# Attention scores of an adaLN block: fp32r products of two parts on half the rows of TensorE, in place of bf16 products of six

### What does this kernel compute?

```python
mod = (silu(c) @ wmod).reshape(2, 6, 1, -1)          # sa, ca, ga, sb, cb, gb
h = layernorm(x) * (1 + ca) + sa
q = rope(h @ Wq)                                      # [B, 16, T, 16]
k = repeat(rope(h @ Wk), 4); v = repeat(h @ Wv, 4)    # 4 key heads
scores = q @ k.T / sqrt(16)
scores = where(causal, -inf, scores + slopes * minimum(pos_k - pos_q, 0))
x = x + ga * ((softmax(scores) @ v) @ Wo)
h = layernorm(x) * (1 + cb) + sb
x = x + gb * top2_of_8_experts(h)                     # silu(h @ down) @ up, weighted by the router
```

### What does the change do?

Queries and keys are split into two parts, high and low, kept as fp32 numbers and declared float32r (a one-pass fp32 product). A head's contraction is now 56 rows: 8 of features and three pairs of parts (high-high, high-low, low-high) of 16. Two query heads stand beside each other in the stack, in rows 0 to 55 and rows 64 to 119, with the keys in both. A slot issues its products in pairs, one from each half of the rows, into two banks, and both heads' maxima are taken by one reduction (20 per group in place of 22; the upper tiles' second part is joined by a minimum). Successive units alternate between the two halves. The causal masks are products of 64 rows in two pieces (128 and 64 columns of a head's tile). Projections of queries and keys come out already turned, so the 144 transposes of parts are gone; the low part is made by GpSimd, which also splits the maxima now. The loops over groups are unrolled, `weigh` stands two steps behind its units, no longer one, in most steps, and most transposes of the output go to a slot's bank.

```diff
-FEATURE_ROW = 32
+MASKED = -1e30
+ROW = 64
+FEATURES = 8
+MAX_ROW = 6
 MAX_PARTS = 2
-Q_PARTS = (0, 0, 0, 1, 1, 2)
-K_PARTS = (0, 1, 2, 0, 1, 0)
-MASKED = -1e30
-KEY_ROW = P - KV_HEADS * HD
+FIRST_PART, LOW_PART, THIRD_PART, ROWS = 8, 24, 40, 56
...
 SLOTS = []
 for _t in range(TT):
-    _per = {0: 4, 1: 4, 2: 2, 3: 2}.get(_t, 1)
-    SLOTS += [(_t, _h, _per) for _h in range(0, GROUP, _per)]
+    _keys = (_t + 1) * P
+    if _t < 2:
+        SLOTS.append((_t, (0, 1), 0, _keys))
+    else:
+        SLOTS += [(_t, (_s,), 0, min(512, _keys)) for _s in range(2)]
+        if 512 < _keys <= 768:
+            SLOTS.append((_t, (0, 1), 512, _keys))
+        elif _keys > 768:
+            SLOTS += [(_t, (_s,), 512, _keys) for _s in range(2)]
...
+        q_parts = nc.dram_tensor("q_parts", [B, HEADS, 2, HD, T], F32, kind="Internal").ap()
+        k_parts = nc.dram_tensor("k_parts", [NG, 2, HD, T], F32, kind="Internal").ap()
...
+        k_stack = [sb(f"k_stack{i}", [P, T], F32R) for i in range(NBUF)]
+        q_stack = [sb(f"q_stack{i}", [P, 2, T], F32R) for i in range(NBUF)]
+        neg_max = sb("neg_max", [P, 2, TT, GROUP])
         max_parts = sb("max_parts", [P, TT, GROUP, MAX_PARTS], BF16)
-        max_rows = sb("max_rows", [MAX_PARTS * GROUP, T], BF16)
-        o_t = sb("o_t", [P, 512])
...
+            def load(n, done, cols=slice(0, T)):
+                b, g = n // KV_HEADS, n % KV_HEADS
+                qs, ks = q_stack[n % NBUF], k_stack[n % NBUF]
+                for r in range(2):
+                    heads = slice(g * GROUP + 2 * r, g * GROUP + 2 * r + 2)
+                    both = slice(ROW * r + FIRST_PART, ROW * r + THIRD_PART)
+                    third = slice(ROW * r + THIRD_PART, ROW * r + ROWS)
+                    sp.dma_start(qs[both, :, cols].bitcast(F32),
+                                 q_parts[b, heads, :, :, cols].rearrange("s a d t -> (a d) s t")).then_inc(done, 16)
+                    sp.dma_start(qs[third, :, cols].bitcast(F32),
+                                 q_parts[b, heads, 0, :, cols].rearrange("s d t -> d s t")).then_inc(done, 16)
+                    first = slice(ROW * r + FIRST_PART, ROW * r + LOW_PART)
+                    both = slice(ROW * r + LOW_PART, ROW * r + ROWS)
+                    sp.dma_start(ks[first, cols].bitcast(F32), k_parts[n, 0, :, cols]).then_inc(done, 16)
+                    sp.dma_start(ks[both, cols].bitcast(F32), k_parts[n, :, :, cols].rearrange("a d t -> (a d) t")
+                                 ).then_inc(done, 16)
...
             def project(q):
+                cols = batch_and_cols(q)[1]
                 pe.wait_ge(h_ready, q * DC + DC)
+                for j in range(3):
+                    if q > 0:
+                        pe.wait_ge(rope_read, 3 * (q - 1) + j + 1)
+                    for c in range(DC):
+                        mm = nc.tensor.matmul(unit_ps[:, j, :], wqkv_sb[:, c, j * P:(j + 1) * P], h_t[:, c, cols],
+                                              start=(c == 0), stop=(c == DC - 1))
+                    mm.then_inc(qkv_mm, 1)
+                if q > 0:
+                    pe.wait_ge(v_read, q)
                 for t in range(4):
-                    if q > 0:
-                        pe.wait_ge(v_read, 4 * (q - 1) + t + 1)
                     for c in range(DC):
                         tok = slice((q % 2 * 4 + t) * P, (q % 2 * 4 + t + 1) * P)
-                        mm = nc.tensor.matmul(unit_ps[:, t, 0:QKV], h_t[:, c, tok], wqkv_sb[:, c, :],
-                                              start=(c == 0), stop=(c == DC - 1))
-                    mm.then_inc(qkv_mm, 1)
...
+            def slot(m, j, ps):
+                tile, heads, lo, hi = SLOTS[j]
+                buf = m % NBUF
...
+                width = hi - lo
+                diagonal = hi == (tile + 1) * P
+                for i, s in enumerate(heads):
+                    for r in (1, 0):
+                        rows = slice(ROW * r, ROW * r + ROWS)
+                        at = r * 512 + i * width
+                        mm = nc.tensor.matmul(ps[:, at:at + width], q_stack[buf][rows, s, tile * P:(tile + 1) * P],
+                                              k_stack[buf][rows, lo:hi], start=(i == 0), stop=not diagonal,
+                                              skip_group_check=True)
+                if diagonal:
+                    for part in range(2):
+                        for i in range(len(heads)):
+                            for r in (1, 0):
+                                rows = slice(ROW * r, ROW * (r + 1))
+                                end = r * 512 + (i + 1) * width
+                                mm = nc.tensor.matmul(ps[:, end - P + part * ROW:end], mask_id[rows, part, :],
+                                                      mask_sb[rows, part, part * ROW:P], start=False, stop=(part == 1),
+                                                      skip_group_check=True)
+                mm.then_inc(slot_mm, 1)
...
+            def unit(n, step, j):
                 half, first, units, blocks, per = STEPS[step]
-                n, buf = group.index, group.buf
+                u, buf, r = first + j, n % NBUF, j % 2
+                if n * UNITS + u >= 3:
+                    pe.wait_ge(unit_exp, n * UNITS + u - 2)
+                rows = slice(ROW * r, ROW * r + ROWS)
+                ps = unit_ps[:, u % 3, :]
+                for s in ((UNIT_HEAD[j] % 2,) if per == 1 else (0, 1)):
+                    for kt, col, width in blocks:
+                        at = col + (s * width if per == 2 else 0)
+                        q_lo = max(half * HALF, kt * P)
+                        mm = nc.tensor.matmul(ps[:, at:at + width], k_stack[buf][rows, kt * P:(kt + 1) * P],
+                                              q_stack[buf][rows, s, q_lo:q_lo + width], start=(at == 0),
+                                              stop=(step not in DIAGONAL), skip_group_check=True)
+                if step in DIAGONAL:
+                    rows = slice(ROW * r, ROW * (r + 1))
+                    for part in range(2):
+                        for at in ((0,) if len(blocks) == per == 1 else (0, blocks[0][2])):
+                            mm = nc.tensor.matmul(ps[:, at:at + (part + 1) * ROW], mask_id[rows, part, :],
+                                                  late_sb[rows, part, 0:(part + 1) * ROW], start=False,
+                                                  stop=(part == 1), skip_group_check=True)
+                mm.then_inc(unit_mm, 1)
+            def scores(n, step):
+                half, first, units, blocks, per = STEPS[step]
                 if step in FIRST_STEP:
                     pe.wait_ge(rows_in, (n * 2 + half) * ROWS_IN + ROWS_IN)
-                events = list(events)
+                events = among(n, step) if n < NG - 1 else list(LAST[step])
                 for j in range(units):
-                    u = first + j
...
+                    unit(n, step, j)
...
+            def high_parts(q):
+                k = q % 2
+                act_e.wait_ge(rot_q, q + 1)
                 if q >= 2:
...
+                    act_e.wait_ge(parts_dma[k], PARTS_DMA)
+                nc.scalar.copy(q_high[:, k, :, :].bitcast(F32R), q_rot[:, k, :, :]).then_inc(high_q, 1)
+                act_e.wait_ge(rot_k, q + 1)
+                nc.scalar.copy(k_high[0:64, k, :].bitcast(F32R), k_rot[0:64, k, :]).then_inc(high_k, 1)
...
+            def sum_keys(q):
+                pool.wait_ge(rope_read, 3 * q + 3)
+                k = q % 2
+                nc.gpsimd.tensor_tensor(k_rot[0:64, k, :], k_rot[0:64, k, :], k_more[0:64, :], ALU.add).then_inc(rot_k, 1)
+            def low_parts(q):
+                k = q % 2
+                pool.wait_ge(high_q, q + 1)
+                if q >= 2:
+                    pool.wait_ge(parts_dma[k], PARTS_DMA)
+                nc.gpsimd.tensor_tensor(q_low[:, k, :, :].bitcast(F32R), q_rot[:, k, :, :], q_high[:, k, :, :],
+                                        ALU.subtract).then_inc(low_q, 1)
+                pool.wait_ge(high_k, q + 1)
+                pool.wait_ge(rot_k, q + 1)
+                nc.gpsimd.tensor_tensor(k_low[0:64, k, :].bitcast(F32R), k_rot[0:64, k, :], k_high[0:64, k, :],
+                                        ALU.subtract).then_inc(low_k, 1)
+            def split_max(m, half):
+                tiles = slice(4 * half, 4 * half + 4)
+                low = neg_max[:, 0, tiles, :]
...
+                nc.gpsimd.tensor_copy(max_parts[:, tiles, :, 0], low).then_inc(hi_own, 1)
+                pool.wait_ge(hi_own, m * 2 + half + 1)
+                nc.gpsimd.tensor_tensor(max_parts[:, tiles, :, 1], low, max_parts[:, tiles, :, 0], ALU.subtract
+                                        ).then_inc(max_split, 1)
...
+            def rotate(q):
+                k, cols = q % 2, batch_and_cols(q)[1]
...
+                for side, into in enumerate((q_rot[:, k, :, :], q_more)):
```

(144 more changed lines are left out.)

717 lines of the change are left out of this document (257 added, 460 removed).

### What did one profiled run look like?

The page is one execution under the profiler, slowest core; times in us unless marked ns, Lnnn a source line. Parts: engine busy times, 40 slices in busy tenths (PEclk is TensorE's granted clock), DMA queues, the critical chain, the costliest instruction groups (busy, mean ns, idle before and its releaser), DMA issues.

```text
span 398.7 us, 7591 instructions
## 1 busy us (share of the span) xinstructions
PE 348.1 (87%) x2704; PEld 196.3 (49%) x2704; DVE 270.4 (68%) x471; ACT 229.3 (58%) x412; POOL 33.0 (8%) x25
## 2 busy tenths in 40 slices
PE   3997437898999999999995999999999999989864
PEld 3664434553345345446442644543463476449853
DVE  5899807687667686686676367676767727236876
ACT  3445750746556746866762676667568555662721
POOL 2039760000000000000000000000000000000020
PEclk9999976999999999999999699999999999999999
DMA  7900363636006103400700260070000000000006
GB/s 253 313 20 0 99 185 112 150 51 96 7 2 103 27 2 59 69 2 24 107 1 3 46 83 1 2 111 19 0 2 2 0 2 2 1 2 2 1 0 210
DMA packets 16935, 21.62 MB, mean 54 GB/s; under 512 B 2502, under 2 KB 12678, under 8 KB 16646
## 3 DMA queue, kind: packets, MB, share of 16 engines
q1 hardware_dynamic: 16902, 21.16, 23.7%
HBM read 14.99 MB, written 6.03 MB: 53 GB/s over the span
## 4 chain that ended last, share of the span: by engine, by line
PE 64%; DVE 22%; issue 4%; ACT 4%; DMA 3%; SPq 2%; POOLq 0%; POOL 0%; ACTq 0%; DVEq 0%
PE unit_ps L552 17%; PE unit_ps L523 14%; PE slot_ps L498 14%; DVE neg_max L1147 11%; PE slot_ps L502 3%; PE unit_ps L528 2%; PE slot_ps L656 2%; PE unit_ps L656 2%; PE unit_ps L562 2%; PE unit_ps L411 2%; DMA x_sb<-in_x 2%; DVE normed L1052 1%; PE slot_ps L479 1%; ACT max_rows L853 1%; DVE probs L1079 1%
## 5 line engine op out<-in xcount | busy, mean ns | idle before, releaser
L1147 DVE TENSOR_REDUCE neg_max<-slot_ps 128x1 f32<-128x640 f32 (+7 forms) x176 | 172.6, 1025 | 81.8 <-PE slot_ps L502 81.8
L845 ACT ACTIVATE probs<-unit_ps 128x512 f32<-128x512 f32 x288 | 161.7, 600 | 82.6 <-PE unit_ps L528 64.7
L523 PE MATMUL unit_ps<-q_stack,k_stack 128*128 128x512 bf16 (+3 forms) x384 | 110.3, 332 | 5.2 <-issue 4.2
L498 PE MATMUL slot_ps<-k_stack,q_stack 128*128 128x512 bf16 (+3 forms) x384 | 93.8, 335 | 17.4 <-DVE neg_max L1147 6.3
L552 PE MATMUL unit_ps<-probs,v_now 128*32 128x512 f32 (+3 forms) x768 | 75.6, 496 | 0.2
L523 PEld LDWEIGHTS unit_ps<-q_stack,k_stack 128*128 128x128 bf16 x384 | 37.2, 98 | 64.5 <-ACT probs L845 34.7
L498 PEld LDWEIGHTS slot_ps<-k_stack,q_stack 128*128 128x128 bf16 x384 | 29.9, 100 | 38.6 <-DVE neg_max L1147 17.5
L528 PE MATMUL unit_ps<-after_sb,ident_bf 128*128 128x128 bf16 x256 | 48.2, 222 | 0.0
L502 PE MATMUL slot_ps<-causal_sb,ident_bf 128*128 128x128 bf16 x256 | 44.1, 225 | 0.0
L502 PEld LDWEIGHTS slot_ps<-causal_sb,ident_bf 128*128 128x128 bf16 x256 | 24.3, 101 | 22.0 <-issue 1.2
L552 PEld LDWEIGHTS unit_ps<-probs,v_now 128*32 128x32 f32 x768 | 18.2, 109 | 27.3 <-issue 20.8
(11 more groups left out here) (117 smaller groups left out, 293.0 us busy)
## 6 DMA issues: line engine op xcount, KB each, us to landing
q_stack<-q_parts SPq DMA_DIRECT2D x42, 128.0 KB
q_parts<-early_t SPq DMA_DIRECT2D x12, 256.0 KB, 3.1
x_sb<-in_x SPq DMA_DIRECT2D x4, 512.0 KB, 7.0
q_stack<-in_q_const SPq DMA_DIRECT2D x8, 256.0 KB
out_y<-x_sb SPq DMA_DIRECT2D x8, 256.0 KB, 2.8
k_stack<-k_parts SPq DMA_DIRECT2D x14, 96.0 KB
wmod_sb<-in_w_mod SPq DMA_DIRECT2D x1, 1024.0 KB, 6.8
q_stack<-max_rows SPq DMA_DIRECT2D x64, 2.0 KB
```

The lines of the kernel that those rows point to most:

```text
L498: mm = nc.tensor.matmul(ps[:, base + lo:base + hi], lhs, k_stack[buf][:, lo:hi], start=opens, stop=False, skip_group_check=True)
L523: mm = nc.tensor.matmul(ps[:, at:at + width], k_stack[buf][:, kt * P:(kt + 1) * P], q_stack[buf][:, head, q_lo:q_lo + width], start=(at == ...
L845: nc.scalar.activation(probs[:, u % P_RING, :], unit_ps[:, u % 3, :], ACT.Exp).then_inc(unit_exp, 1)
L1147: nc.vector.tensor_reduce(neg_max[:, tile, head:head + heads], src, AX.X, ALU.max, negate=True).then_inc(slot_max, 1)
```

### How long did it take before?

| | |
|---|---|
| time, median of 3 runs | 400.07 us (395.89 to 400.07) |
| profiled execution, span | 398.7 us |
| PE busy | 348.1 us (87%), 2704 instructions |
| PEld busy | 196.3 us (49%) |
| DVE busy | 270.4 us (68%) |
| ACT busy | 229.3 us (58%) |
| POOL busy | 33.0 us (8%) |
| chain that ended last | PE 64%, DVE 22%, issue 4%, ACT 4%, DMA 3% |

### Faster or slower?

The kernel now needs 8.1% more time.

The kernel after took 432.41 us (median of 4 runs, 430.31 to 437.65), the kernel before 399.64 us in the same measurements: a ratio of 1.0805, 95% interval 1.0762 to 1.0848. It is slower by 33 us, where 46 us less had been forecast.

A forecast was written before the change was run, and what follows sets the result against it. TensorE was taken to bound the attention, busy 33.9 us of a 35 us period. From 400 us, 44 came off eight groups and 4 off the opening, giving 352, stated as 354; range 325 to 392 us.

The forecast's parts named there:

- the slot products cost about half: minus 4 to 5 us a group: Attention groups: float32r at the bf16 rate, with two 56-row products side by side, saves 4 to 5 us of 11.7.
- the rival that was named, half the rate: Score products: float32r streams slower or weight loads don't hide; units grow about 8 us a group, about 440 us; chance 0.14.
- A period of about 29.5 us: Attention: each of eight groups falls from about 35 us to 29.5, 5.5 us less each, 44 us in all.
- The opening, forecast as 4 us less: Before attention: part transposes, copies and a store go, VectorE and GpSimd work grows; 4 us less of 77.

### Why was the prediction wrong?

The forecast was 354 us, range 325 to 392, with 0.82 on faster; the kernel took 432.41 us against 399.64.

**The main cause: TensorE's clock, for which the sum had no term.** The kernel after ran 130 us at 1.2 GHz, the one before 20 us. In each of the second to the seventh group the clock falls within 3 us behind a wait of TensorE of 1.55 us for ScalarE's copy of the turned maxima, and stays low for 7 to 27 us in which TensorE is busy nearly all the time. With seven unread full-row products put into that wait, and nothing else changed, the kernel took 410.35 us: 22 of the 33 us are the clock's, by that one gap. Neither half-row products nor the gap was enough by itself in the steady groups of this kernel. With the same products on all 128 rows and the gap still there, the clock stayed at 1.00 in the steady groups (that kernel took 497.27 us, for the pairing it gave up and for masks of another height, which were not told apart). With half-row products and the gap removed (the copy three exponentials earlier), it stayed at 1.00 too, and the kernel took 402.86 us. That the rows count was shown from the other side as well: the kernel before, with only its score products cut to 64 rows, lost the clock after 14 us in which TensorE was busy for 13.61, and took 552.0 us. One thing stays open: in the last group the clock fell for 3 to 10 us with no such gap ahead in every variant of the kernel after, full rows included. A profile's busy share doesn't show this: it was 86% after and 87% before. The Trainium skill's page "TensorE: Matmul & The Clock Gate" (Part 1, the HAM clock gate) says that a hardware monitor sets the clock by how busy the array has been, at one of two levels; the levels agree with the traces (0.5 and 1.0), and the runs add that the rows that the products use matter beside it.

**The first-pass score products: "the slot products cost about half: minus 4 to 5 us a group".** The mechanism was right. Two products of 512 columns in different halves of the rows start within 0.01 us of each other, and such a pair takes 0.235 us where the next is ready, as much as one product on full rows (0.233 us); in about half of the places the next pair starts only after 0.33 to 0.34 us, which with the same stacks read as bf16 is 0.22 to 0.24 us. So float32r streams at nearly the bf16 rate (0.216 us), and the rival that was named, half the rate, was not what happened. That the time came near to its 440 us is chance. The rival also named weight loads that don't hide, and that came true in part, as the next paragraph shows. Part 3 (packing small matmuls) of the same page of the Trainium skill says that tiles in distinct row groups start within some nanoseconds of each other; the traces agree (3 to 12 ns).

**"A period of about 29.5 us", from 35.** The period is the time of one group of four heads. This step failed twice. The 35 us were the length of a window; as a mean over all eight groups of the kernel before they hold, but a steady group took 32.8 us, so 5.5 us less would have been 27.3. And at the full clock, with the gap filled, a group of the kernel after takes 32.8 to 32.9 us: no gain at all. Two costs that the sum left out have the size of most of the 5.5 us. The gap is worth 1.6 us (31.2 us without it). The fp32 operands are worth 2.5 us in eight of a group's ten steps: with the same stacks read as bf16 those took 23.6 us, not 26.1, and the kernel 398.65 us. A weight load takes 0.19 us at the full clock in fp32 and 0.10 in bf16, so most of it is probably theirs; what is the streaming's was not told apart. The same page of the Trainium skill ties the fast weight load to types other than fp32 (Part 2); the traces agree. Even with the copy earlier and the opening's waits filled, the change only breaks even: 399.32 us, against 399.43 us for the kernel before.

**The opening, forecast as 4 us less.** The first exponential comes 1.8 us earlier, but ahead of it TensorE waits 12.4 us for the DMA of the first maxima, and the clock is down for most of the first group, which takes 48.6 us and took 39.4. With that wait and a later one of 2.1 us filled with unread products, on top of the earlier copy, the first group shrinks from 54.1 to 46.0 us. How much of the rest is the new order was not tested.

**The end** had no term in the sum. The last group with what follows takes 88.2 us and took 78.0, at a clock of 0.97. With the copy earlier and the opening's waits filled it is still 86.6 us, so it is a cost of the new order of steps, shown in size but not traced to one wait.

**The range** of 325 to 392 us held only outcomes in which the pairing pays. The one way to a slower kernel that was named had a chance of 0.14 and stood for another mechanism. The real one lay in a quantity for which neither had a term, the granted clock.

### What carries over to other kernels?

When a change lets TensorE's products use fewer rows, the clock becomes a term of the sum: look for each wait of TensorE that stands between such products, and mend those first (here a copy moved ahead of three exponentials was worth 30 us of 432). Read the period from two like events, not from a convenient window. And a type that streams at full rate can still load its weights at half of it; price both.

### What was not expected of the hardware?

- Half-row products keep the clock at 2.4 GHz for whole groups when no gap of this size stands between them (31.2 us groups at 1.00), but once it is down they don't bring it back soon: 16.00 of 16.00 us busy at 0.50, in a fall that lasted 27 us. Other falls beside them lasted 7 to 10 us. With the kernel before's score products on 64 rows the clock stood at 0.50 for 40 us in which TensorE was busy for all 40. In the kernel before itself a fall lasted 7 us.
- Changing the height of the products costs by itself: a mask on 128 rows starts 0.32 us after a 512-column product on 64 rows, and 0.22 us after one on 128 rows.
- Unread products in a wait can make a kernel faster: 1.3 us of them per group took 22 us off the whole.
